# A two-layer language-model tower: binarized MLP weights kept as signs, one softplus unit of eighteen computed from |x|

**Profiler page.** How to read it: one execution, slowest core, us unless ns; L and a number is a source line. 1 busy time by engine, 2 the same in 40 slices (tenths; PEclk the granted TensorE clock), 3 DMA queues, 4 the chain that set the end, 5 groups by cost and what they waited for, 6 DMA issues and landing times. The chain is left out here.

```text
span 1199.9 us, 17891 instructions
## 1 busy us (share of the span) xinstructions
PE 930.4 (78%) x5667; PEld 531.9 (44%) x5667; DVE 846.3 (71%) x1507; ACT 650.6 (54%) x852; POOL 479.9 (40%) x368
## 2 busy tenths in 40 slices
PE   5877766766766666757999429779998999887999
PEld 4756222222212222644666227434444444346788
DVE  1973899999999999465777485677676776428332
ACT  2533888888888988222333133125554555665451
POOL 5033887887787787114666254600000000004000
PEclk9979587787787877866999759769998999999899
DMA  6226640230330000091222403933124330000001
GB/s 217 91 79 184 106 53 15 39 53 12 41 52 0 0 1 1 1 383 51 89 89 86 145 29 121 207 41 50 30 32 54 54 55 2 2 1 1 14 23 36
DMA packets 46313, 76.19 MB, mean 63 GB/s; under 512 B 7648, under 2 KB 28384, under 8 KB 45856
## 3 DMA queue, kind: packets, MB, share of 16 engines
q1 hardware_dynamic: 41216, 60.80, 22.4%
q0 software_dynamic: 5024, 14.42, 3.7%
HBM read 53.11 MB, written 21.89 MB: 63 GB/s over the span
## 5 line engine op out<-in xcount | busy, mean ns | idle before, releaser
L572 PE MATMUL ps<-stacks 96*128 96x512 bf16 (+7 forms) x768 | 226.8, 373 | 121.0 <-DVE soft_probs L747 106.0
L762 POOL TENSOR_TENSOR soft_probs<-soft_probs 128x1024 f32<-128x1024 f32 x144 | 272.6, 1893 | 73.7 <-DVE soft_probs L747 72.5
L1453 DVE TENSOR_REDUCE mx<-ps 128x1 f32<-128x512 f32 (+3 forms) x384 | 184.2, 549 | 63.8 <-PE ps L1389 55.3
L1436 ACT ACTIVATE probs<-ps 128x1024 f32<-128x1024 f32 (+2 forms) x160 | 148.2, 938 | 125.4 <-PE ps L576 94.8
L572 PEld LDWEIGHTS ps<-stacks 96*128 96x128 bf16 (+1 forms) x768 | 75.1, 107 | 260.1 <-DVE soft_probs L747 190.0
L737 DVE TENSOR_SCALAR soft<-ps 128x1024 f32<-128x1024 f32 x144 | 174.9, 1215 | 16.8 <-PE ps L576 15.1
L747 DVE TENSOR_TENSOR soft_probs<-ps,soft 128x1024 f32<-128x1024 f32 x144 | 175.7, 1220 | 4.7 <-ACT soft L726 3.9
L724 ACT ACTIVATE soft<-soft 128x1024 f32<-128x1024 f32 x144 | 152.0, 1056 | 45.5 <-DVE soft L737 40.5
L726 ACT ACTIVATE soft<-soft 128x1024 f32<-128x1024 f32 x144 | 152.2, 1057 | 4.6
L1386 PE MATMUL ps<-stacks 96*128 96x512 bf16 (+3 forms) x384 | 117.7, 359 | 17.9 <-DVE mx L1453 10.4
L601 PE MATMUL ps<-soft_probs,vg 128*32 128x512 f32 (+3 forms) x768 | 106.4, 650 | 15.7 <-ACT oT L609 10.2
(11 more groups left out here) (196 smaller groups left out, 1441.2 us busy)
## 6 DMA issues: line engine op xcount, KB each, us to landing
stacks<-qk_parts SPq DMA_DIRECT2D x192, 128.0 KB, 5.5
qk_parts<-splits SPq DMA_DIRECT2D x32, 384.0 KB, 2.8
ew<-in_expert_w SPq DMA_DIRECT2D x8, 768.0 KB, 9.5
eb<-in_expert_b SPq DMA_DIRECT2D x1, 3072.0 KB, 20.2
raw_w<-in_w SPq DMA_DIRECT2D x2, 1024.0 KB, 9.7
x_rows<-ffn_xn SPq DMA_DIRECT2D x2, 1024.0 KB, 4.8
ffn_xT<-y_rows SPq DMA_DIRECT2D x8, 256.0 KB, 5.4
ew<-y_rows SPq DMA_DIRECT2D x8, 256.0 KB, 5.6
```

The lines of the kernel that those rows point to most:

```text
L572: last = nc.tensor.matmul(ps[:, first_bank + bank, col:col + cols], stack[0:rows_, 1, j, i * P:(i + 1) * P], stack[0:rows_, 0, j, q0:q0 + ...
L762: nc.gpsimd.tensor_tensor(pr, pr, pr, ALU.mult).then_inc(sq_done, 1)
L1436: nc.scalar.activation(units.filled(probs[:, s % NP], s), units.filled(ps[:, 2 * (s % 2):2 * (s % 2) + 2, :], s), ACT.Exp).then_inc(p_done, 1)
L1453: nc.vector.reduce_max(dst, ps[:, MAX_BANKS[w % 3], 0:keys], AX.X).then_inc(am_done, 1)
```

**Starting point.**

| What | Before |
|---|---|
| Time, median of three runs | 1200.51 us |
| Profiled execution, time and span | 1201.88 us, span 1199.9 us |
| Busy: TensorE, VectorE, ScalarE, GpSimd | 930.4, 846.3, 650.6, 479.9 us |
| Softplus attention, about 130 to 490 us: VectorE lines L737 and L747 | 174.9 + 175.7 us busy, 16.8 + 4.7 us idle before |
| The same, ScalarE lines L724 and L726 | 152.0 + 152.2 us busy, 45.5 + 4.6 us idle before |
| MLP products (L864) | first at 1099.1, last at 1196.9 us |
| ScalarE in the MLP: Gelu starts of one chunk (L1563), hidden blocks 5 to 8 | 1106.37, 1107.76, 1109.16, 1110.56 us |
| One load of a ScalarE function table in the trace | 1.28 us |
| MLP weights: last VectorE low part (L272) / last ScalarE copy (L328) ends | 59.1 / 58.1 us |

**Computes.**

```python
h = _L0_tok_ref(x, ...)
h = h + _L0_attn_ref(_layernorm(h), ...)
h = h + _L0_ffn_ref(_layernorm(h), ...)      # 8 experts, top 2
h = h + _L1_attn_ref(_layernorm(h), ...)
h = h + _L1_ffn_ref(_layernorm(h), ...)

def _L0_attn_ref(x, ...):
    scores = jnp.einsum('bhqd,bhkd->bhqk', q, k) * hs ** (-0.5)
    p = jax.nn.softplus(scores)
    p = p * p * causal
    attn = p / (jnp.sum(p, axis=-1, keepdims=True) + 1e-09)
    ...

def _L1_ffn_ref(x, w1, b1, w2, b2):          # w1 (1024, 256), w2 (256, 1024)
    def _binarize(w):
        alpha = jnp.mean(jnp.abs(w), axis=1, keepdims=True)
        bw = alpha * jnp.sign(w)
        return w + (bw - w)
    h = jnp.einsum('bsd,hd->bsh', x, _binarize(w1)) + b1
    h = jax.nn.gelu(h, approximate=False)
    return jnp.einsum('bsh,dh->bsd', h, _binarize(w2)) + b2
```

**Patch.** The binarized weights of the MLP are kept as their signs alone (exact in one fp32r part), so a product is two matmuls: sign x high, sign x low. The row factor alpha of the first layer goes into the scale of the Gelu activation; that of the second is spread over the partitions by two matmuls with a matrix of ones, and multiplies each output tile in a VectorE instruction of its own. Hidden blocks and output tiles now alternate, two blocks and one tile. In both QKV stages the rounding to the middle bf16 part goes from VectorE to GpSimd. In softplus attention unit 8 of 18 has no cap: ScalarE reads |x| from PSUM, takes Exp(-|x|) and Ln(1+.), and VectorE adds max(x,0).

```diff
@@ -122,8 +122,10 @@
...
         rb_sb = sb("rb_sb", [P, NE])
-        w1T = [sb(f"w1T{n}", [P, KC, HC * P], F32R) for n in range(2)]
-        w2T = [sb(f"w2T{n}", [P, HC, D], F32R) for n in range(2)]
+        w1T = sb("w1T", [P, KC, HC * P], F32R)
+        w2T = sb("w2T", [P, HC, D], F32R)
+        alpha = sb("alpha", [P, HC + KC])
+        alpha2 = sb("alpha2", [P, D])
         b1_sb = sb("b1_sb", [P, HC])
@@ -147,8 +149,8 @@
...
         emb_done, h_ready = sem("emb_done"), sem("h_ready")
-        alpha_step, sign_done, eff_done, wT_ps, wT_hi, wT_lo = (
-            sem(n) for n in ("alpha_step", "sign_done", "eff_done", "wT_ps", "wT_hi", "wT_lo"))
+        alpha_step, sign_done, wT_ps, wT_done, diag_made, alpha_ps, alpha_row = (
+            sem(n) for n in ("alpha_step", "sign_done", "wT_ps", "wT_done", "diag_made", "alpha_ps", "alpha_row"))
         st_done, mv_done, sd_done, rsd_done, xn_done, xn_T, xT_done, xlo_done = (
@@ -166,7 +168,8 @@
...
                 sgn_w2 = sb("sgn_w2", [P, KC, HC * P], scope=scope)
-                alpha = sb("alpha", [P, HC + KC], scope=scope)
+                ones_f = sb("ones_f", [P, P], scope=scope)
+                alpha_diag = sb("alpha_diag", [P, KC, P], scope=scope)
                 idf = sb("idf", [P, NT], scope=scope)
@@ -214,10 +217,10 @@
...
                             ).then_inc(gathered[t], 16)
-                def w_dst(part, n):
+                def w_dst(n):
                     if n < 4:
-                        return w1T[part][:, n // 2, (n % 2) * 512:(n % 2) * 512 + 512]
-                    return w2T[part][:, 2 * (n - 4):2 * (n - 4) + 2, :].rearrange("p c d -> p (c d)")
+                        return w1T[:, n // 2, (n % 2) * 512:(n % 2) * 512 + 512]
+                    return w2T[:, 2 * (n - 4):2 * (n - 4) + 2, :].rearrange("p c d -> p (c d)")
                 @block.vector
@@ -248,30 +251,21 @@
...
                     for sg, w in both:
-                        nc.vector.tensor_scalar(sg[:], w[:], 0.0, None, ALU.is_gt).then_inc(sign_done, 1)
+                        nc.vector.tensor_scalar(sg[:], w[:], 0.0, None, ALU.is_lt).then_inc(sign_done, 1)
                     for n, (sg, w) in enumerate(both):
                         dve.wait_ge(sign_done, 1 + n + 1)
-                        nc.vector.scalar_tensor_tensor(sg[:], w[:], 0.0, sg[:], ALU.is_lt,
+                        nc.vector.scalar_tensor_tensor(sg[:], w[:], 0.0, sg[:], ALU.is_gt,
                                                        ALU.subtract).then_inc(sign_done, 1)
+                    nc.vector.memset(ones_f[:], 1.0).then_inc(diag_made, 1)
                     dve.wait_ge(alpha_step, 1 + 4)
-                    parts = [(sgn_w1[:, c, :], raw_w1[:, c, :], alpha[:, c:c + 1]) for c in range(HC)] + \
-                            [(sgn_w2[:, k, :], raw_w2[:, k, :], alpha[:, HC + k:HC + k + 1]) for k in range(KC)]
-                    for n, (sg, w, al) in enumerate(parts):
-                        dve.wait_ge(sign_done, 1 + 2 + (1 if n < HC else 2))
-                        nc.vector.scalar_tensor_tensor(sg, sg, al, w, ALU.mult, ALU.add).then_inc(eff_done, 1)
-                    for n, (sg, w) in enumerate(both):
-                        dve.wait_ge(eff_done, 1 + (HC + KC if n else HC))
-                        nc.vector.tensor_tensor(sg[:], w[:], sg[:], ALU.subtract).then_inc(eff_done, 1)
+                    dve.wait_ge(const_made, 1 + 9)
+                    for k in range(KC):
+                        nc.vector.tensor_scalar(alpha_diag[:, k, :], ident[:], alpha[:, HC + k:HC + k + 1], None,
+                                                ALU.mult).then_inc(diag_made, 1)
                     for t in range(NT):
...
                         nc.vector.bn_stats(stats[:, t, :], h[:, t, :]).then_inc(st_done, 1)
-                    for n in range(len(W_BLOCKS) // 4):
-
-                        dve.wait_ge(wT_hi, 1 + n + 1)
-                        nc.vector.tensor_tensor(w_dst(1, n), ps[:, 4 + n % 4, :], w_dst(0, n).bitcast(F32),
-                                                ALU.subtract).then_inc(wT_lo, 1)
-
                 @block.tensor
@@ -297,10 +291,15 @@
...
                                 last.then_inc(emb_done, 1)
-                    pe.wait_ge(eff_done, 1 + HC + KC + 2)
+                    pe.wait_ge(diag_made, 1 + 1 + KC)
+                    for k in range(KC):
+                        last = nc.tensor.matmul(ps[:, 0, k * P:(k + 1) * P], ones_f[:], alpha_diag[:, k, :],
+                                                start=True, stop=True)
+                    last.then_inc(alpha_ps, 1)
+                    pe.wait_ge(sign_done, 1 + 4)
                     for n in range(len(W_BLOCKS) // 4):
                         if n >= 4:
-                            pe.wait_ge(wT_lo, 1 + n - 3)
+                            pe.wait_ge(wT_done, 1 + n - 3)
                         for i in range(4):
@@ -323,9 +322,11 @@
...
                                                      scale=tok_scale[:, bass.ds(b * TB + t - 1, 1)]).then_inc(h_ready, 1)
+                    act.wait_ge(alpha_ps, 1 + 1)
+                    nc.scalar.activation(alpha2[:], ps[:, 0, 0:D], ACT.Copy).then_inc(alpha_row, 1)
                     for n in range(len(W_BLOCKS) // 4):
                         act.wait_ge(wT_ps, 1 + n + 1)
-                        nc.scalar.activation(w_dst(0, n), ps[:, 4 + n % 4, :], ACT.Copy).then_inc(wT_hi, 1)
+                        nc.scalar.activation(w_dst(n), ps[:, 4 + n % 4, :], ACT.Copy).then_inc(wT_done, 1)
         def reach(n):
@@ -418,10 +419,6 @@
...
                 def _(dve):
-                    def rounded(m, u):
-                        dve.wait_ge(qk_r, 1 + NF * m + u + 1)
-                        nc.vector.tensor_copy(splits[:, u % 4, 1, :], rest[:, u % 4, :]).then_inc(qk_mid, 1)
-
                     def remainders(b):
@@ -431,9 +428,6 @@
...
                                                            ALU.subtract).then_inc(qk_r, 1)
-                            if u:
-                                rounded(m, u - 1)
-                        rounded(m, NF - 1)
                     ln_vector(dve, n0, 0, xn)
@@ -450,6 +444,8 @@
...
                         for u in range(NF):
+                            pool.wait_ge(qk_r, 1 + NF * m + u + 1)
+                            nc.gpsimd.tensor_copy(splits[:, u % 4, 1, :], rest[:, u % 4, :]).then_inc(qk_mid, 1)
                             pool.wait_ge(qk_mid, 1 + NF * m + u + 1)
@@ -662,6 +658,7 @@
...
             sem(n) for n in ("sc_ps", "cap_done", "e_done", "ln_done", "mx_done"))
+        mag_done = sem("mag_done")
         sq_done = sem("sq_done")
@@ -671,6 +668,8 @@
...
             assert NU % NP == 0
+            MAG = [8]
+            CAPS = [u for u in range(NU) if u not in MAG]
             with ExitStack() as scope:
@@ -720,8 +719,15 @@
...
                             x = units.filled(soft[:, ring(i, s)], s)
-                            act.wait_ge(cap_done, 1 + NU * it + s + 1)
-                            nc.scalar.activation(x, x, ACT.Exp).then_inc(e_done, 1)
+                            if s in MAG:
+                                act.wait_ge(sc_ps, 1 + NU * it + s + 1)
+                                act.wait_ge(mx_done, reach(NU * it + s - 2))
+                                nc.scalar.activation(x, sc(i, s), ACT.Abs).then_inc(mag_done, 1)
+                                act.wait_ge(mag_done, 1 + len(MAG) * it + MAG.index(s) + 1)
+                                nc.scalar.activation(x, x, ACT.Exp, scale=-1.0).then_inc(e_done, 1)
+                            else:
+                                act.wait_ge(cap_done, 1 + len(CAPS) * it + CAPS.index(s) + 1)
+                                nc.scalar.activation(x, x, ACT.Exp).then_inc(e_done, 1)
                             act.wait_ge(e_done, 1 + NU * it + s + 1)
@@ -731,7 +737,7 @@
...
                     def step(it, rnd, i, s):
-                        if s < NU:
+                        if s in CAPS:
                             dve.wait_ge(sc_ps, 1 + NU * it + s + 1)
@@ -744,7 +750,11 @@
                             dve.wait_ge(pv_done, 1 + values_used(units, it, v, NP))
-                            nc.vector.tensor_tensor(pr, sc(i, v), x, ALU.max).then_inc(mx_done, 1)
+                            if v in MAG:
+                                nc.vector.scalar_tensor_tensor(pr, sc(i, v), 0.0, x, ALU.max,
+                                                               ALU.add).then_inc(mx_done, 1)
+                            else:
+                                nc.vector.tensor_tensor(pr, sc(i, v), x, ALU.max).then_inc(mx_done, 1)
                         for qc in turn(units, s, LAG, 3):
@@ -1504,6 +1514,7 @@
...
             sem(n) for n in ("hid_ps", "hid_f", "hid_hi", "hid_lo", "mo_ps", "mo_done", "b2_done", "stored"))
+        mo_scaled = sem("mo_scaled")
         HB_ = (0, 1, 4, 5)
@@ -1511,6 +1522,7 @@
...
```

(99 more changed lines are left out.)

**Effect.** Faster: a run takes 2.7% less time than it did.

The changed kernel takes 1169.35 us (median of four runs, 1166.19 to 1171.13) against 1201.54 us of the kernel before; the ratio is 0.9729, with a 95% interval of 0.9703 to 0.9756. The profiled execution took 1170.45 us, its span is 1168.7 us.

| Stage | Before, us | After, us | Difference, us |
|---|---|---|---|
| Embedding, weights of the MLP | 59.5 | 58.7 | -0.8 |
| QKV, layer 0 | 60.9 | 59.0 | -1.9 |
| Softplus attention | 369.0 | 368.5 | -0.5 |
| Projection and experts | 213.5 | 213.6 | 0.0 |
| QKV, layer 1 | 62.3 | 60.1 | -2.3 |

A forecast was written before the change was run, and what follows sets the result against it. TensorE was taken to bound the MLP, VectorE and ScalarE together softplus attention, with QKV near the DMA's pace; -26.7 + 0.4 + 0 - 2 - 0.6 = -28.9 gave 1171.6, said as 1172 us, range 1167 to 1178 us.

The forecast's parts named there:

- The MLP: MLP behind the first hidden chunk: TensorE is the limit, two matmuls instead of three remove a third of 80.2 us, -26.7 us.
- a second VectorE instruction at the end: Last output tile of the MLP: it gains a second VectorE instruction, +0.4 us.
- the slow start: MLP, first full TensorE chunk at a reduced granted clock: its loss of about 2.9 us stays.
- The step that was mis-sized in the MLP: MLP chunks on TensorE follow each other without a gap; three hidden and four output chunks at full clock are 80.2 us.
- That comparison of sums: MLP: ScalarE needs about 11.2 us for a chunk's eight blocks against 15.3 us of TensorE, so TensorE stays the limit.
- Softplus: Softplus attention: the wait for ScalarE's longer chain eats the 1.1 us cap removed; 0 us, ±0.3 us in each of eight groups.
- The case against the forecast: Softplus attention: |x| needs another function table, 4.7 us in each of eight groups, 37 us, or 1209 us; slower had 0.02.
- QKV: Both QKV stages: GpSimd near the DMA's pace, rounding no longer waits for the next remainder; about -1 us per layer, -2 us.
- The embedding: Embedding stage: it ends when ScalarE's copies end, 1 us earlier less the added copy, -0.6 us.

**Why the prediction was right, and where its terms were off.**

**The MLP: the main cause of the gain.** The prediction said that TensorE sets the pace of the MLP behind the first hidden chunk, and that two matmuls instead of three save a third of it, 26.7 us less 0.4 us for a second VectorE instruction at the end. This is the measured cause: the stage from its first product is 24.9 us shorter (100.8 to 76.0), of 31.2 us in all, and with a third matmul put back into each product, all else as changed, it takes 101.3 us again and the kernel 1192.2 us instead of 1169.4 (medians; the runs with the third matmul reach from 1189.9 to 1196.9 us, and the 101.3 us are from the slowest of them). The step of two hidden blocks and one tile is 3.75 us with two matmuls and 5.63 us with three.

**What did not shrink.** The first hidden chunk was said to be paced by ScalarE and the slow start behind it to stay. From the first product to that of the second chunk it is 16.0 us before (1099.07 to 1115.11) and 16.2 us after (1092.74 to 1108.90), though TensorE has a third less to do in it: ScalarE takes the eight blocks at 1.33 us each, 1094.88 to 1105.54, and then, with VectorE, prepares the input of the second chunk up to 1108.84. The first step then takes 6.6 us at a granted clock of 0.53, near half speed, so 1.2 GHz for most of it, where the following ones take 3.75 at 1.00; the 2.9 us lost are the same as before, when the second chunk took 14.2 us and the third 11.4. That they are the same is in part luck: in three other traces with the same MLP this step took 5.2 to 5.4 us at 0.69 to 0.71, which loses only 1.5 to 1.6 us.

**The step that was mis-sized in the MLP.** The prediction had TensorE busy without a gap up to the end. It stands still for 0.76 us before the last four tiles (0.76 to 0.79 us in five traces), since no hidden blocks of a further chunk are there to cover ScalarE's and VectorE's work on the last block. That and 0.3 us by which the full-speed chunks were taken too long (79.1 us from the starts, not 80.2, a third is 26.4) make up the difference between 26.3 and 24.9 us, within some 0.3 us. One trace does not fix the size more closely: in four others with the same MLP the stage took 74.7 to 75.9 us, a gain of 24.9 to 26.1 us over the one trace before.

**The order was needed.** The prediction took it that TensorE stays the limit because ScalarE needs 11.2 us for a chunk against 15.3 us. That comparison of sums is right for the changed kernel, but it does not hold in every order: with two matmuls to a product and the old order, eight hidden blocks and then four tiles, the kernel takes 1175.8 us and the MLP 81.6. The low parts of the chunk stand ahead of the tiles' evictions in VectorE's queue and come at ScalarE's 1.33 us each, so both PSUM buffers of the tiles stay full and TensorE waits 4.4 us in three waits, and after one of them runs 5.6 us at a mean granted clock of 0.70. The alternation is worth about 6 us. It is worth that only with the faster TensorE, as far as the runs show: with three matmuls and alternation the stage was no shorter than in the kernel before (101.3 against 100.8 us).

**Softplus: right in its mechanism, a little too low in size.** The prediction said that ScalarE's |x| eats the cap that VectorE saves: 0 us, give or take 0.3 us in each of eight groups. The trace shows it: the maximum of unit 7 comes 0.8 us sooner, and that of unit 8 waits 0.64 us for ScalarE and starts 3.0 us behind it instead of 2.3; over the stage VectorE is busy 9.7 us less and waits 9.2 us more. With all units capped the kernel takes 1169.6 us, which is the same time; the stage itself is 369.0 and 370.5 us in the two traces without |x| and 367.7 us in the mean of five with it, so about 2 us are gained, within what the prediction allowed, though single traces of one arrangement differ by 1.5 us. With neither |x| nor cap in that unit (Exp taken straight from the scores, scaled by 0.01), the waits of 5.3 us ahead of its sum are gone, the stage is 363.1 us and the kernel 1164.0 us: dropping VectorE's cap is worth more than some 2 us only if ScalarE's chain does not grow, and even then less than the 9.7 us that VectorE is spared. The case against the forecast, an extra function table for |x|, did not occur: the stage has one table load of 1.28 us, at its start. By the Trainium skill, page "ScalarE: Activation LUTs", section "Table sets: the hidden batching unit", abs is one of the cheap functions that every set carries; the trace agrees.

**QKV: right in direction, the size too small and the reason half right.** The prediction gave 1 us a layer, because GpSimd's 0.6 + 1.18 us would be near the DMA's pace and the rounding no longer waits for the next remainder. The stages are 1.9 and 2.3 us shorter. The first is firm: 60.9 and 61.0 us in two traces with the late rounding (on VectorE, behind the next unit's remainder, as before the change), 58.7 to 59.1 us in six with the early one (on GpSimd, or on VectorE directly behind its own remainder). The second is not: it is 60.1 to 62.4 us with the early rounding, and 62.3 and 64.3 us with the late one. With the early rounding the first low part starts 1.9 us sooner behind the same remainder, in a ring of four buffers that is refilled only when its DMA is done; in layer 0 ScalarE waits 14.9 and 14.1 us for that DMA with the late rounding (two traces) and 9.2 to 10.4 us with the early one (six traces). Part of this comes back as more waiting for TensorE, 9.7 and 10.1 us against 11.8 to 12.9; the two together shrink by about 2 us, as the stage does. No run changed the ring itself. The prediction had no row for the DMA's pace, and GpSimd's 0.6 + 1.18 us per unit did not set the length of the stage. That GpSimd does the rounding is not the reason either: with the rounding on VectorE directly behind its own remainder the kernel takes 1169.3 us, with it behind the next unit's remainder 1171.9 us (the intervals of the two ratios overlap, the lengths of the layer 0 stage do not). The Trainium skill, page "GPSIMD Engine Reference", section "3.1 Elementwise — side-by-side cycle accounting", has a two-input addition of 2048 float32 at 1.96 times VectorE's time on GpSimd; no run here has that addition on both engines, and the cast of 512 columns takes 610 ns on GpSimd against 440 ns on VectorE, 1.4 times.

**The rest.** The embedding was given 0.6 us and has 0.8 us (0.4 to 1.9 us over the traces of all changed kernels). Softmax attention, which the change does not touch, is 0.8 us shorter in one trace against one; that lies within the spread of the traces, where this stage takes 330.7 to 333.7 us, and is left unexplained. The terms of the prediction sum to -28.9 us, the spans of the profiles differ by 31.2 us and the medians by 32.2 us. That the total came this close is partly luck: the MLP gave 1.4 us less than forecast, and QKV (2.2 us more), softplus (0.5), embedding (0.2) and softmax attention (0.8) gave more.

**What to carry to other kernels.**

Where a weight takes two levels times a row factor, keep the levels as the operand and put the factor into a scale behind the product: a split product then needs one matmul less in three, and nearly all of it shows where TensorE sets the pace. When one engine gets faster, look again at the order of the others: a queue in which slow arrivals stand ahead of the evictions that the fast engine waits for was hidden by the old pace. Before moving an instruction to an idle engine, try it at another place in the queue of its own engine.

**What the runs showed of the hardware.**

- A wait of the same length was followed by different clocks. In the kernel with the old MLP order TensorE stood still for 1.98 us twice, each time after 11.4 us of work without a gap at a granted clock of 1.00; the tiles after the first (1141.4 to 1147.0) ran at a mean granted clock of 0.70, those after the second (1160.2 to 1166.0) at 1.00:

```profile
1141.40:1147.00 5.60, 5.54 (x33) 5.54 (x34) 2.04 (x6) 0.00 (x0) 0.00 (x0) 0.70 0.29 97
...
1160.20:1166.00 5.80, 5.76 (x49) 5.76 (x50) 2.89 (x7) 0.00 (x0) 0.00 (x0) 1.00 0.27 90
```

- On ScalarE |x| read from PSUM took 1005 ns for 1024 columns, less than Exp or Ln from SBUF to SBUF (1056 and 1057 ns). It goes with the source and not with the function: with unit 8's Exp read straight from PSUM, that Exp took 1005 ns too.

```profile
L725 ACT ACTIVATE soft<-ps 128x1024 f32<-128x1024 f32 x8 | 8.0, 1005 | 0.0
```

- On VectorE max(x,0) + y, with three operands, took as long as the plain maximum (1224 and 1220 ns).
